# Attention of an eight-core decoder: a third score bank, separate banks for keys and maxima, two sets of banks for the transposed scores, and a tail split by head group

**Profile.** One profiled execution on the slowest core, in us unless ns is written; L12 is line 12 of the kernel. 1 busy time (PEld: TensorE's weight loads), 2 busy tenths in 40 slices (PEclk: granted clock), 3 DMA queues, 4 the chain that ended last, 5 costly groups with the idle time before them and its releaser, 6 DMA issues.

```text
span 170.4 us, 2925 instructions; the slowest of 8 cores (166.7 to 170.4 us)
## 1 busy us (share of the span) xinstructions
PE 147.9 (87%) x1092; PEld 93.5 (55%) x1092; DVE 88.8 (52%) x292; ACT 76.6 (45%) x152; POOL 37.8 (22%) x57
## 2 busy tenths in 40 slices
PE   0699999998988988889878879988968999999990
PEld 0247356675733545533343435544545699999980
DVE  0092489655599972648789460134794414112134
ACT  3158785496016372264567064521144366332410
POOL 8000282154510011493034243202002000000002
PEclk9999999999999997899995555999999999999997
DMA  4499400099996000000000000000000000000001
GB/s 123 101 280 317 176 4 6 18 315 292 332 340 288 0 4 0 0 0 0 3 2 1 5 0 1 4 0 0 4 0 0 0 0 2 4 0 0 0 4 31
DMA packets 2872, 11.33 MB, mean 66 GB/s; under 512 B 473, under 2 KB 1321, under 8 KB 2346
## 3 DMA queue, kind: packets, MB, share of 16 engines
q1 hardware_dynamic: 2570, 10.88, 19.6%
q10 hardware_dynamic: 288, 0.26, 0.6%
HBM read 10.98 MB, written 0.13 MB: 65 GB/s over the span
## 4 chain that ended last, share of the span: by engine, by line
PE 65%; DVE 19%; issue 5%; POOL 4%; DMA 3%; ACT 2%; POOLq 0%; DVEq 0%; ACTq 0%
PE bank L1416 10%; PE bank L1398 9%; PE bank L1281 4%; PE bank L983 4%; PE bank L976 4%; DVE level_mem L859 3%; DMA w_in<-in_w_in 3%; PE bank L1234 2%; PE bank L1261 2%; POOL rstd L388 2%; PE bank L1008 2%; DVE x L671 2%; PE bank L1216 2%; DVE stats L660 2%; PE bank L1050 2%
## 5 line engine op out<-in xcount | busy, mean ns | idle before, releaser
L388 POOL TENSOR_TENSOR rstd<-var,minus_half 128x2 f32<-128x2 f32 (+1 forms) x12 | 7.5, 625 | 76.9 <-DVE var L665 76.7
L976 PE MATMUL bank<-warm 128*128 128x512 bf16 x91 | 23.6, 392 | 0.0
L445 ACT ACTIVATE level_mem<-bank 128x512 f32<-128x512 f32 (+2 forms) x30 | 12.6, 435 | 19.3 <-PE bank L1398 17.0
L859 DVE CUSTOM_DVE_ANT_0 level_mem<-bank,s_pack_sel 128x512 bf16<-128x512 f32 (+1 forms) x32 | 16.9, 554 | 8.1 <-PE bank L1234 8.1
L1416 PEld LDWEIGHTS bank<-experts,level_mem 128*128 128x128 f32 x144 | 18.6, 191 | 1.0 <-ACT level_mem L445 0.2
L1416 PE MATMUL bank<-experts,level_mem 128*128 128x128 f32 x144 | 18.9, 276 | 0.0
L1398 PE MATMUL bank<-x5T,experts 128*128 128x256 f32 x72 | 18.5, 382 | 0.0
L959 DVE SCALAR_TENSOR_TENSOR hq_mem<-bank,gates,hq_mem 128x128 f32<-128x128 f32 x16 | 5.6, 350 | 18.5 <-PE bank L1416 18.5
L445 ACT ACTIVATE decay_mem<-bank 128x896 f32<-128x896 f32 (+1 forms) x12 | 9.7, 821 | 10.6 <-PE bank L1261 9.6
L976 PEld LDWEIGHTS bank<-warm 128*128 128x128 bf16 x91 | 8.8, 101 | 9.0 <-issue 1.3
L1398 PEld LDWEIGHTS bank<-x5T,experts 128*128 128x128 f32 x72 | 12.4, 191 | 1.5 <-ACT x5T L445 0.5
(11 more groups left out here) (252 smaller groups left out, 274.9 us busy)
## 6 DMA issues: line engine op xcount, KB each, us to landing
experts<-in_w SPq DMA_DIRECT2D x3, 1536.0 KB, 19.4
s_pack_sel<-in_pack_sel SPq DMA_DIRECT2D x1, 1712.0 KB, 10.9
s_pack_ffn<-in_pack_ffn SPq DMA_DIRECT2D x1, 768.0 KB, 8.3
s_pack_cross<-in_pack_cross SPq DMA_DIRECT2D x1, 748.0 KB, 11.1
s_pack_lev<-in_pack_lev SPq DMA_DIRECT2D x1, 576.0 KB, 5.4
s_pack_mem<-in_pack_mem SPq DMA_DIRECT2D x1, 576.0 KB, 11.9
s_pack_out<-in_pack_out SPq DMA_DIRECT2D x1, 384.0 KB, 9.4
s_pack_bc<-in_pack_bc SPq DMA_DIRECT2D x1, 320.0 KB, 5.2
```

What stands on the lines that cost most here:

```text
L388: pool.tensor_tensor(rstd[:, k - 1, tt], var[:, k - 1, tt], minus_half[:, tt], ALU.pow).then_inc(rstd_ready[k - 1], 1)
L445: return nc.scalar.activation(out_, in_, func, **kw)
L859: last = V.tensor_tensor_reduce(out=masked_scores[:, n % 4, lo:lo + keys], in0=dst[:, lo:lo + keys], in1=tri_q[:, T - keys:], scale=1.0, s ...
L976: mmul(bank[free][:], warm[:, 0:P], warm[:], start=True, stop=True)
```

**Old kernel.**

| what | us |
|---|---|
| time, median of 3 runs | 171.75 |
| the profiled execution's own time | 172.22 |
| its span, slowest core (core 7) | 170.4 |
| spans of the 8 cores | 166.7 to 170.4 |
| TensorE busy in the span | 147.9 |
| VectorE, ScalarE, GpSimd busy | 88.8, 76.6, 37.8 |
| mean granted TensorE clock of core 7 | 0.934 |
| first stacking of queries (L1216) starts | 73.05 |
| last projection matmul of the attention (L1348) ends | 116.41 |

**Reference program.**

```python
def _L1_attn_ref(x, W_key, W_query, W_value, W_proj):
    ...
    def proj(W):
        return jnp.einsum('btc,oc->bto', x, W).reshape(b, t, h, hd).transpose(0, 2, 1, 3) * inv_sqrt_c
    k = proj(W_key)
    q = proj(W_query)
    v = proj(W_value)
    scores = jnp.einsum('bhqd,bhkd->bhqk', q, k) * hd ** (-0.5)
    causal = jnp.tril(jnp.ones((t, t), dtype=bool))
    scores = jnp.where(causal, scores, -jnp.inf)
    weight = jax.nn.softmax(scores, axis=-1)
    out = jnp.einsum('bhqk,bhkd->bhqd', weight, v)
    out = out.transpose(0, 2, 1, 3).reshape(b, t, h * hd)
    out = jnp.einsum('bto,po->btp', out, W_proj) * W_proj.shape[-1] ** (-0.5)
    return out
```

**Modification.** Scores go through three banks (2, 3, 0) in place of two, stacked keys through banks 7 and 4, maxima through 6, 7 and 1, and bank 1 is left to the stacked queries. Transposed scores of pairs 4 and 6 take banks 2, 3 and 0, the others 4, 5 and 6. TensorE's and ScalarE's orders are written out anew: the keys of later quads move, `weigh(0)` stands behind the last score tile, and two `turned_scores` follow each other in the tail. The filler matmuls ahead of `turned_scores(6)` go from 6 to 2, the 6 ahead of `weigh(3)` are left out, and the 4 behind it become 3. After the weighing, head group 0 is copied (by VectorE), transposed, divided, transposed back and projected for itself, before and behind `weigh(3)`; head group 1 follows in two halves of 128 queries, each with its own semaphore counts. The transposition back is a matmul against the identity that writes 64 partitions. The queue of the appends gets a wait for the earlier quad's appends.

```diff
@@ -36,7 +36,12 @@
 LATER = 7 * OWN
 POOL_PAIRS = 6
 
-KEYS_BETWEEN = ((2, 3, 4), (5, 6, 7), (), ())
+KEY_BANKS = (7, 4, 7, 4, 7, 4, 4, 7)
+SCORE_BANKS = (2, 3, 0)
+MAX_BANKS = (6, 7, 1, 1)
+TURNED_BANKS = ((4, 6),) * 4 + ((2, 0), (4, 6), (2, 0), (4, 6))
+TURNED_AHEAD = (None, 0, 1, 2, None, 3, 4, 5)
+VALUE_BANKS = (7, 1)
 NE = 8
 SLICES = NE + 1
...
@@ -332,6 +337,12 @@
         def at(par, extra=0):
             return slice(64 * par, 64 * par + PARTS * HD + extra)
 
+        def turned_values(hg, u):
+            return bank[4 + u] if hg else bank[7][:, u * P:2 * P]
+
+        def turned_weighed(hg, u):
+            return bank[7 - hg * u][64 * hg:64 * hg + 64, u * P:(u + 1) * P]
+
         def diagonals(n):
             slot = n % 4
...
@@ -358,6 +369,8 @@
 
             for g in range(QUADS):
                 sp.wait_ge(mT_sb, g + 1)
+                if g >= 1:
+                    sp.wait_ge(appended, 32 * g)
                 for par in range(2):
                     base = 64 * par + PARTS * HD
...
                 if n >= 4:
                     act.wait_ge(pv_done, n // 2 - 1)
+                later, t0 = TURNED_BANKS[n]
                 act.wait_ge(st_ps, 2 * n + 1)
-                do(prob[:, n % 4], banks[:, 4:6, 0:LATER], ACT.Exp, scale=SCORE_SCALE).then_inc(exp_done, 1)
+                do(prob[:, n % 4], banks[:, later:later + 2, 0:LATER], ACT.Exp, scale=SCORE_SCALE).then_inc(exp_done, 1)
                 act.wait_ge(st_ps, 2 * n + 2)
-                do(prob0[:, n % 4], tiles(bank[6], Q), ACT.Exp, scale=SCORE_SCALE).then_inc(exp_done, 1)
+                do(prob0[:, n % 4], tiles(bank[t0], Q), ACT.Exp, scale=SCORE_SCALE).then_inc(exp_done, 1)
 
             stacked_k(0)
             stacked_q(0)
             stacked_k(1)
-            for g in range(QUADS):
-                if KEYS_BETWEEN[g]:
-                    stacked_k(KEYS_BETWEEN[g][0])
-                if g >= 2:
-                    exponents(2 * (g - 2))
-                if g >= 1:
-                    maxima(g - 1)
-                if g + 1 < QUADS:
-                    stacked_q(g + 1)
-                if KEYS_BETWEEN[g]:
-                    stacked_k(KEYS_BETWEEN[g][1])
-                if g >= 2:
-                    exponents(2 * (g - 2) + 1)
-                if KEYS_BETWEEN[g]:
-                    stacked_k(KEYS_BETWEEN[g][2])
-            exponents(4)
+            stacked_k(2)
+            stacked_q(1)
+            stacked_k(3)
+            stacked_k(4)
+            stacked_k(5)
+            maxima(0)
+            stacked_q(2)
+            stacked_k(6)
+            stacked_k(7)
+            exponents(0)
+            maxima(1)
+            stacked_q(3)
+            exponents(1)
+            maxima(2)
+            exponents(2)
+            exponents(3)
             maxima(3)
-            exponents(5)
-            act.wait_ge(pv_done, 2)
-            do(pvs[:, 0], bank[7][:, 0:Q], ACT.Copy).then_inc(pvs_ready, 1)
-            exponents(6)
-            exponents(7)
+            for n in range(4, NPAIR):
+                exponents(n)
+            act.wait_ge(attT_ps, 1)
+            do(attT[0:64], bank[7][0:64, 0:Q], ACT.Copy).then_inc(attT_sb, 1)
             act.wait_ge(pv_done, 4)
-            do(pvs[:, 1], bank[0][:, 0:Q], ACT.Copy).then_inc(pvs_ready, 1)
-            act.wait_ge(attT_ps, 1)
-            do(attT[:], bank[4][:, 0:Q], ACT.Copy).then_inc(attT_sb, 1)
+            for u in range(NU):
+                do(pvs[:, 1, u * P:(u + 1) * P], bank[1][:, u * P:(u + 1) * P], ACT.Copy).then_inc(pvs_ready, 1)
+            for u in range(NU):
+                act.wait_ge(attT_ps, 2 + u)
+                do(attT[64:128, u * P:(u + 1) * P], turned_weighed(1, u), ACT.Copy).then_inc(attT_sb, 1)
 
...
                     row_maxima(g + 1, 2, 6)
 
+            def weighed(hg, first, end):
+                turned = turned_values(hg, first // 4)[:, 0:(end - first) * 32].rearrange("p (a k) -> p a k", k=32)
+                den = rden[:, hg, first:end]
+                chain(V.reciprocal(den, turned[:, :, 16:18]))
+                V.tensor_tensor(attq[:, hg].rearrange("p u (j s d) -> p (u j) s d", s=2, d=HD)[:, first:end],
+                                turned[:, :, 0:16].rearrange("p a (s d) -> p a s d", d=HD),
+                                den[:, :, :, None].broadcast_to([P, end - first, 2, HD]), ALU.mult).then_inc(attq_ready, 1)
+
+            dve.wait_ge(pv_done, 2)
+            V.tensor_copy(pvs[:, 0], bank[7][:, 0:Q]).then_inc(pvs_ready, 1)
+            dve.wait_ge(pvT_ps, 1)
+            weighed(0, 0, NU * 4)
+
             live = live_as(live_k)
             for n in range(POOL_PAIRS, NPAIR):
                 for i, diagonal in enumerate(diagonals(n)):
                     dve.wait_ge(exp_done, 2 * n + i + 1)
                     V.tensor_tensor(diagonal, diagonal, live[i], ALU.min).then_inc(live_dve, 1)
 
-            dve.wait_ge(pvT_ps, 1)
-            turned = bank[1][:].rearrange("p (a k) -> p a k", k=32)
-            chain(V.reciprocal(rden[:], turned[:, :, 16:18]))
-            V.tensor_tensor(attq[:].rearrange("p u (a s d) -> p (u a) s d", s=2, d=HD),
-                            turned[:, :, 0:16].rearrange("p a (s d) -> p a s d", d=HD),
-                            rden[:, :, :, None].broadcast_to([P, NU * 8, 2, HD]), ALU.mult).then_inc(attq_ready, 1)
+            for u in range(NU):
+                dve.wait_ge(pvT_ps, 2 + u)
+                weighed(1, 4 * u, 4 * u + 4)
 
             for u in range(NU):
...
 
             def stack_keys(p):
-                if p >= 2:
-                    pe.wait_ge(k_stacked, p - 1)
+                if KEY_BANKS[p] in KEY_BANKS[:p]:
+                    pe.wait_ge(k_stacked, max(q for q in range(p) if KEY_BANKS[q] == KEY_BANKS[p]) + 1)
                 for i in range(3):
-                    last = mmul(bank[(0, 7)[p % 2]][:], sel_k[:, p, i], part[0][i][:], start=i == 0, stop=i == 2)
+                    last = mmul(bank[KEY_BANKS[p]][:], sel_k[:, p, i], part[0][i][:], start=i == 0, stop=i == 2)
                 last.then_inc(k_ps, 1)
 
             def stack_queries(g):
 
                 if g >= 1:
                     pe.wait_ge(q_stacked, g)
-                if g >= 2:
-                    pe.wait_ge(mT_sb, g - 1)
                 for pr in range(2):
                     for i in range(3):
                         last = mmul(bank[1][:, pr * Q:(pr + 1) * Q], sel_q[:, 2 * g + pr, i], part[1][i][:],
...
@@ -1224,11 +1247,11 @@
                     n = 6 * g + k
                     u = int(k < 4)
                     keys = (u + 1) * 2 * P
-                    dst = bank[2 + n % 2]
+                    dst = bank[SCORE_BANKS[n % 3]]
                     if k in (0, 2):
                         pe.wait_ge(k_stacked, 2 * g + k // 2 + 1)
-                    if n >= 2:
-                        pe.wait_ge(s_max, n - 1)
+                    if n >= 3:
+                        pe.wait_ge(s_max, n - 2)
                     for lo, pr, par in ((0, k // 2, k % 2),) if u else ((0, 0, k - 4), (Q, 1, k - 4)):
                         p = 2 * g + pr
...
@@ -1236,28 +1259,41 @@
                     last.then_inc(s_ps, 1)
 
             def maxima(g):
-                pe.wait_ge(q_stacked, g + 1)
+                if g == 0:
+                    pe.wait_ge(v_sb, 1)
+                elif g == 1:
+                    pe.wait_ge(k_stacked, NPAIR)
+                elif g == 2:
+                    pe.wait_ge(q_stacked, QUADS)
+                else:
+                    pe.wait_ge(mT_sb, 3)
                 pe.wait_ge(mp_ready, g + 1)
                 for u in range(NU):
-                    last = turn(bank[1][0:12].bitcast(BF16)[:, u * P:(u + 1) * P],
+                    last = turn(bank[MAX_BANKS[g]][0:12].bitcast(BF16)[:, u * P:(u + 1) * P],
                                 sparts[:, g, u].rearrange("p r s a -> p (r s a)"), identb[:])
                 last.then_inc(mT_ps, 1)
 
 
             def turned_scores(n):
                 pe.wait_ge(appended, 32 * (n // 2) + 32)
-                if n >= 1:
-                    pe.wait_ge(exp_done, 2 * n - 1)
+                later, t0 = TURNED_BANKS[n]
+                ahead = TURNED_AHEAD[n]
+                if n == 0:
+                    pe.wait_ge(k_stacked, NPAIR)
+                elif n == 4:
+                    pe.wait_ge(s_max, 6 * QUADS)
+                else:
+                    pe.wait_ge(exp_done, 2 * ahead + 1)
                 for par, t in ((1, 1), (0, 1), (1, 2), (0, 0), (1, 3), (0, 2), (0, 3), (1, 0)):
                     w = Q - t * OWN
                     if t == 0:
-                        if par == 0 and n >= 1:
-                            pe.wait_ge(exp_done, 2 * n)
+                        if par == 0 and ahead is not None:
+                            pe.wait_ge(exp_done, 2 * ahead + 2)
                         if par == 1:
                             pe.wait_ge(first_t0, n + 1)
```

(140 more changed lines are left out.)

**Predicted.** In the causal attention, VectorE's reductions with TensorE only two tiles ahead, then fillers and the end chain, set the pace; 3.5 + 1.5 + 0.5 + 0.8 = 6.3 us gave 165.4 us, between 161.5 and 170.

**Outcome.** Change in run time: -4.0%.

The kernel after takes 165.22 us (median of 4 runs, 164.28 to 166.94) against 171.69 us (4 runs); the ratio is 0.960, with a 95% interval of 0.954 to 0.965. The profiled execution took 164.87 us, and its slowest core, core 5, has a span of 161.9 us.

A forecast was written before the change was run, and what follows sets the result against it.

The forecast's parts named there:

- The gaps of VectorE: Quads 1 to 3: VectorE's idle gaps of 0.67, 0.67 and 2.13 us between score tiles go, 3.5 us gained.
- More would be there if TensorE kept its full clock: Last quads: clock granted at 0.50, TensorE itself busy 2.95 of 4 us, so nothing beyond 3.5 us was counted.
- The third score bank: Quads: three score banks let TensorE run one tile further ahead of VectorE; part of the 3.5 us term.
- The fillers ahead of `turned_scores(6)`: After the quads: six fillers of 2.31 us on the chain become two, 1.5 us gained.
- the turned scores that need not wait: After the quads: turned scores no longer wait for ScalarE's 0.93 us exponents, 0.5 us gained.
- The chain behind `weigh(3)`: From the copy of pvs to the last projection matmul: 3.24 us becomes about 2.4, 0.8 us gained.
- The way to the other side: Attention's end and beyond: fewer fillers keep the clock at 0.50, about 174 us; slower by over 1% given 0.07.

**Why the prediction was right, and where its terms were off.**

The prediction was 165.4 us, and 165.22 us was measured; the direction and the range hold. That the sum came so close is luck: the quads, forecast at 3.5 us, lost 6.2, and everything behind them, forecast at 2.8 us, lost 1.0. The attention lost 7.15 us where 6.3 were forecast.

**The main cause.** It is the order of TensorE's work in the quads; the largest single piece found is the place of `weigh(0)`, the first weighing of values. In the kernel before it stood between the fourth and the fifth score tile of quad 3. VectorE, which reduces the tiles, was idle for 2.13 us there, and TensorE in turn waited 0.67 us for VectorE's last maxima. TensorE's timeline of the kernel before, core 7, has `weigh(0)` and the last transposition of maxima:

```profile
95.33 1.08 PE L1281 MATMUL bank<-hid_mem,vpad 128*32 128x256 f32 x8
96.19 1.51 PE L1281 MATMUL bank<-decay_mem,vpad 128*32 128x192 f32 x24
...
101.78 0.37 PE L1242 MATMUL bank<-s_pack_lmask,sparts 128*12 128x128 bf16 x2 [0.67 <-DVE sparts L880]
```

Moving this one call behind the last score tile in the kernel before, with everything else left, gives 169.04 us (ratio 0.983, 0.976 to 0.990) and 3.04 us less of attention. Moving it back in the kernel after costs 2.73 us of attention (167.97 us). The second cause is the fillers: putting them back into the kernel after costs 2.49 us of attention (167.21 us), while taking them out of the kernel before gains nothing (173.68 us).

**The gaps of VectorE, forecast at 3.5 us, with no more counted because the clock was at 0.50.** The mechanism is right, the size is not. The forecast took one gap in each of three quads (0.67, 0.67 and 2.13 us). VectorE's waits for tiles were 8.1 us in all and fell to 3.2, and the quads lost 6.2 us (28.86 to 22.66), of which 2.28 us lie between the second and the third transposition of maxima (7.04 to 4.76), where 0.67 had been counted. Some of the 6.2 us only moved: `turned_scores(4)`, a row of 1.24 us on core 7, stood ahead of the fourth transposition and now stands behind it. The step that failed is "More would be there if TensorE kept its full clock", "so I count no more". I took the granted clock of 0.50 as fixed, and as the only bar to a larger gain. It was neither. Between those two transpositions the mean granted clock rose from 0.65 to 0.99, and the time at half clock in the attention fell from 17.4 to 7.0 us, so that TensorE's work without fillers took 31.09 us instead of 33.65. But clock alone does not shorten this stretch: with 11 fillers in the gaps of the kernel before it took 7.06 us at a mean clock of 0.95, and the time stayed at 171.89 us. What a full clock without those fillers would be worth stays open.

**The third score bank, named first among the means.** It was overrated. With two banks again in the kernel after the quads took 24.52 us, 1.86 more, but the kernel took 165.21 us, the same as with three. The weighing behind them ran in 9.20 us instead of 10.37, and on core 0 the clock was at 1.00 from 98 us on, where it was 0.88 with three banks.

**The fillers ahead of `turned_scores(6)`, forecast at 1.5 us, and 0.5 us for the turned scores that need not wait.** The weighing stretch from the fourth transposition to the end of `weigh(3)` fell by only 0.61 us (10.98 to 10.37). The prediction left out that `turned_scores(4)`, which stood ahead of the last maxima, and the transpositions (0.37 and 0.43 us) and residual matmuls (0.59 us) that stood behind `weigh(3)` now lie in this stretch on TensorE's path, and it missed the new wait for GpSimd in front of `weigh(1)` (0.47 us on core 5). With all fillers of before put back into the kernel after, the attention took 38.79 us, so leaving them out is worth 2.49 us there. The term was too small for the fillers and too large for the stretch. Where the turned scores' own half us went was not measured by itself.

**The chain behind `weigh(3)`, forecast at 0.8 us.** Right mechanism, half the size: from the end of `weigh(3)` to the end of the attention 3.51 us became 3.11, 0.40 us less, on every core (the forecast's 3.24 us began at the copy). With the fillers of before put back it is 3.30 us, so half of the 0.40 us is one filler less (3 in place of 4) and only 0.2 us is the split. Each half of 128 queries still passes the same steps, copy, transposition, division, transposition, copy, projection. The copies and the division shrink with the data (the reciprocal from 0.36 to 0.21 us), but not in proportion.

**The way to the other side, about 174 us: without fillers the clock stays at 0.50 to the end.** It did not happen in the kernel after, whose TensorE has no gap of more than 0.12 us from the start of `weigh(1)` to the end of the attention on six of the eight cores, and one of 0.25 and of 0.33 us on the two others. Something of it does exist: the kernel before with the fewer fillers of after took 173.68 us (ratio 1.010, 1.001 to 1.020), and four of its eight cores had 20.5 to 23.9 us of the attention at half clock, against 17.4 us before. Which way the fillers' term goes depended on the order around them.

**What stays open.** Measured one at a time, the parts are 2.7 to 3.0 us for `weigh(0)`, 2.5 us for the fillers, about 0.5 us for the third bank and 0.2 us for the split end, 5.9 to 6.2 of 7.15 us; whether they add up was not measured. The largest piece that was not taken apart is the stretch from the second to the third transposition of maxima: 1.85 of its 2.28 us are still gained with two score banks (5.19 us), and `weigh(0)` stands behind it. `turned_scores(2)` was moved out of it, and the banks of keys, maxima and turned scores changed as well. For `weigh(0)` the banks were left as they were; for the other moves no kernel has the new banks and the old order, so there order and banks are told apart by argument alone.

**What to carry to other kernels.**

When two engines hand tiles to each other, look for the longest piece of foreign work that stands between two tiles in the producer's order, and for the place where the producer waits for the consumer's last result. Here moving the first into the second was worth more than another buffer: 3.0 us of attention for one moved call against 0.5 us for a third bank.

A filler's price cannot be read from its duration. Read whether the instruction behind it would have waited. Where it would have, in the old order, taking 11 fillers out gained nothing; where TensorE was busy on both sides, in the new order, they cost 2.5 us.

Don't take a granted clock of 0.50 as given in a stretch whose waits the change removes, and don't count on a fuller clock to shorten a stretch in which the waits stay.

**What the runs showed of the hardware.**

Small VectorE operations on 8 elements per partition, which take 0.17 us elsewhere, took 0.30 to 0.99 us when they met GpSimd's masking (the longest in the kernel before with fillers in its gaps). Timelines of the kernel before, core 7, VectorE and then GpSimd (start us, us):

```profile
91.34 0.54 DVE L869 CAST sparts<-smax 128x8 bf16<-128x8 f32 x1
91.91 0.37 DVE L870 TENSOR_TENSOR srest<-smax,sparts 128x8 f32<-128x8 f32 x1
...
93.50 0.85 DVE L880 TENSOR_TENSOR sparts<-srest,sparts 128x8 bf16<-128x8 f32 x1
```

```profile
90.86 0.99 POOL L437 TENSOR_TENSOR decay_mem<-decay_mem,s_pack_sel 128x384 int32<-128x384 int32 x1 [2.09 <-ACT decay_mem L445]
91.81 0.46 POOL L437 TENSOR_TENSOR hid_mem<-hid_mem,s_pack_sel 128x128 int32<-128x128 int32 x1
...
93.33 1.00 POOL L437 TENSOR_TENSOR decay_mem<-decay_mem,s_pack_sel 128x384 int32<-128x384 int32 x1 [1.07 <-ACT decay_mem L445]
```

Each of the three ends within 0.03 us of the end of GpSimd's operation (91.88 and 91.85, 92.28 and 92.27, 94.35 and 94.33). The score reductions, which read a bank and one operand of SBUF, keep their 0.68 us beside the same GpSimd operations. The Trainium skill, page "SBUF — State Buffer", section "Who interferes with whom", says that a VectorE operation in a two-port mode, as a cast can be, and a GpSimd operation exclude each other for a whole instruction, and that a VectorE operation with two SBUF inputs contends with a GpSimd operation that reads SBUF. These three rows, a cast and two operations with two SBUF inputs, agree. It matters because these three small operations stand on the way to the maxima: in quads 2 and 3 of the kernel before they lose about 1.8 us on core 7, in the kernel after, core 5, about 0.5 us. No kernel was run that changes this alone.

I had also not expected that a loss of 1.86 us in one stretch could come back in the next. With two score banks the quads are longer and the weighing is shorter by 1.17 us. The rows show only that the clock was back at 1.00 sooner; whether the two are always tied in this way was not tested.
